# Seven block products in place of eight in the second product of a graph layer, with its left side turned ahead

## What was changed

The 16 row blocks are taken as 8 pairs (i, i + 8), and the 16 tiles of the inner dimension and the 512 columns of z are each cut in two halves. Each pair is then a 2 x 2 by 2 x 2 block product, made by seven block products of 8 tiles x 3 passes x 256 columns (Strassen's scheme in Winograd's form). VectorE makes four sums of blocks of adj a pair (`side_sum`, each 128x1024), seven low parts of the same size (`side_low`), and adds each of the seven results into its quarter of x (`add_product`); PSUM banks go on collecting from one product to the next, so that a result is added where it serves two quarters. ScalarE makes seven high parts (`side_high`) and most of the normalising. The sums on the side of z are made once, by GpSimd (`z_difference`), while the first product runs its last eleven panels.

The rows of adj are no longer turned in the second product. During those same eleven panels all 16 row blocks are loaded in strips by halves of 512 KB, turned on VectorE, and stored turned in HBM (`scratch`); the second product loads its blocks from there. A half takes four loads and eight stores. VectorE does the turns in order with its other work, at the places that `HALVES` gives. The loads of the second product wait until all stores are done.

```diff
-    REST = [3, 2, 1] + list(range(NR - 1, G - 1, -1))
-
-    MADE = list(range(NR, NB)) + [0] + REST
-    GROUPS = [3, 0, 2, 1]
+    REST = [4, 5, 6, 7, 8, 1, 9, 2, 10, 3, 11]
+    H = D // 2
+    HK = NB // 2
+    PAIRS = NB // 2
+
+    KK = [4, 5, 6, 7, 0, 1, 2, 3]
+    ON_FLY = 5
+    B11, T1, T2, T3, T4, B21, B22 = range(7)
+
+    TURNED = [m for i in range(PAIRS) for m in (i, i + HK)]
+    HALVES = [10, 3, 2, 3, 2, 3, 2, 3, 2, 2]
+
+    PRODUCTS = [("a11", B11), ("s1", T1), ("s2", T2), ("s4", B22), ("s3", T3), ("a12", B21), ("a22", T4)]
+    RING = 4
...
+    scratch = nc.dram_tensor("turned_rows", [NB, P, NB, P], F32, kind="Internal").ap()
+    scratch_strips = scratch.rearrange("m (t b) (g s) c -> m s b g t c", b=S, s=NS)
...
-        acc_rest = [ps[:, G + 3], csum, ps[:, G + 2], ps[:, 0]]
-        acc2 = [ps[:, 1], ps[:, 2]]
+        acc_rest = [ps[:, G + 3], csum, ps[:, G + 2]]
+        acc_x = [ps[:, 0, 0:H], ps[:, 1, 0:H]]
+        acc_y, acc_z = ps[:, 2, 0:H], ps[:, 3, 0:H]
...
-            def load_strips(q, j):
+            def load_strips(h):
+                m, e = TURNED[h // 2], h % 2
                 for s in (0, 2, 1, 3):
-                    sp.dma_start(strips[j][S * s:S * s + S], a_strips[q, s]).then_inc(s_row2[j], 16)
+                    sp.dma_start(strips[e][S * s:S * s + S], a_strips[m, s, :, :, 2 * e:2 * e + 2]).then_inc(s_strip[e], 16)
+
+            def keep_turned(h):
+                m, e = TURNED[h // 2], h % 2
+                sp.wait_ge(s_turn, 2 * h + 2)
+                for s in (0, 2, 1, 3):
+                    for g in range(2):
+                        sp.dma_start(scratch_strips[m, s, :, 2 * e + g],
+                                     turned[e][S * s:S * s + S, CB * g:CB * g + CB]).then_inc(s_kept[e], 16)
+
+            def load_side(i, name):
+                e, (row2, half) = i % 2, (int(name[1]) - 1, int(name[2]) - 1)
+                done = {"a11": 1, "a12": 6, "a21": 5, "a22": 7}[name]
+                if i >= 2:
+                    sp.wait_ge(s_mm2, 7 * (i - 2) + done)
+                    if name in ("a11", "a22"):
+                        sp.wait_ge(s_sum, 4 * (i - 2) + 4)
+                sp.dma_start(side_f[e][name], scratch[i + HK * row2, :, HK * half:HK * half + HK]).then_inc(s_raw[name][e], 16)
...
+            sp.wait_ge(s_tc, chunk_at(NB))
+            for h in range(2):
+                load_strips(h)
+            for h in range(2 * NB):
+                keep_turned(h)
+                if h + 2 < 2 * NB:
+                    load_strips(h + 2)
+            for e in range(2):
+                sp.wait_ge(s_kept[e], 128 * NB)
+            for name in ("a11", "a21", "a22"):
+                load_side(0, name)
+            sp.wait_ge(s_u8, 1)
+            load_side(0, "a12")
+            load_x(0)
...
+                    z_difference(c, T1, half_of(z_top, 1), half_of(z_top, 0), ALU.subtract)
+                if bottom:
+                    pool.wait_ge(s_zb, c + 1)
+                    z_difference(c, T3, half_of(z_bot, 1), half_of(z_top, 1), ALU.subtract)
+                    pool.wait_ge(s_zd, 4 * c + 2)
+                    z_difference(c, T2, z_part(c, T3, 1, 1, False)[:, 0], half_of(z_top, 0), ALU.add)
+                    pool.wait_ge(s_zd, 4 * c + 3)
+                    z_difference(c, T4, half_of(z_bot, 0), z_part(c, T2, 1, 1, False)[:, 0], ALU.subtract)
...
-            def multiply2(q, j, ready=lambda i: None):
-                for i, g in enumerate(GROUPS):
-                    ready(i)
-                    pe.wait_ge(s_lo2, NC * q + i + 1)
-                    for t in range(CB):
-                        last = passes(acc2[j], w_hi2(j)[:, CB * g + t], w2_lo[j][:, CB * g + t],
-                                      z_tile(g, 0, t), z_tile(g, 1, t),
-                                      i == 0 and t == 0, i == NC - 1 and t == CB - 1)
+            def multiply2(i, s):
+                j, (_, b) = 7 * i + s, PRODUCTS[s]
+                acc = (acc_x[i % 2], acc_z, acc_x[i % 2], acc_z, acc_x[i % 2], acc_y, acc_x[i % 2])[s]
+                seen = (7 * (i - 1), 7 * (i - 1) + 4, 7 * i + 1, 7 * i + 2, 7 * i + 3, 7 * (i - 1) + 6, 7 * i + 5)[s]
+                pe.wait_ge(s_lo2, j + 1)
+                if seen > 0:
+                    pe.wait_ge(s_c, seen)
+                hi, lo = ring[j % RING], low_of(j)
+                for c in range(HK):
+                    if i == 0 and c == HK - 1:
+                        pe.wait_ge(s_zl, 4 * c + (1 if b == B11 else 2 if b == T1 else 3 if b in (B21, B22) else 4))
+                    last = passes(acc, hi[:, KK[c]], lo[:, KK[c]], z_part(c, b, 1, 0)[:, 0], z_part(c, b, 1, 1)[:, 0],
+                                  s in (0, 1, 5) and c == 0, c == HK - 1, s in (2, 3, 4, 6))
...
+            pe.wait_ge(s_zl, 4 * HK - 4)
+            for i in range(PAIRS):
+                for s in range(7):
+                    multiply2(i, s)
...
+            def side_high(j):
+                i, name = j // 7, PRODUCTS[j % 7][0]
+                if j >= RING:
+                    act.wait_ge(s_mm2, j - RING + 1)
+                elif j < 2:
+                    act.wait_ge(s_mm, len(REST) - 1)
+                else:
+                    act.wait_ge(s_u8, 1)
+                if name in SUMS:
+                    act.wait_ge(s_sum, 4 * i + SUMS.index(name) + 1)
+                else:
+                    act.wait_ge(s_raw[name][i % 2], 16 * (i // 2 + 1))
+                nc.scalar.activation(ring[j % RING], raw_of(j), ACT.Copy).then_inc(s_hi2, 1)
...
+            def turn(h):
+                e = h % 2
+                dve.wait_ge(s_strip[e], 64 * (h // 2 + 1))
+                if h >= 2:
+                    dve.wait_ge(s_kept[e], 128 * (h // 2))
+                for g in range(2):
+                    nc.vector.transpose(turned[e][:, CB * g:CB * g + CB].rearrange("p t (q u) -> p u t q", u=NS),
+                                        strips[e][:, :, g].rearrange("p u (t b) -> p u t b", b=S)).then_inc(s_turn, 1)
...
+            turn_some(4)
             rest_low(1)
-            z_low(0, acc_last[0])
-            z_low(1, acc_last[1])
+            turn_some(HALVES[0] - 4)
...
+            for n in range(len(HALVES) - 1):
+                turn_some(1)
+                if n == 0:
+                    rest_low(3)
+                elif n >= 2:
+                    rest_low(n + 2)
+                z_after(n)
+                turn_some(HALVES[n + 1] - 1)
...
+            def add_product(i, s):
+                e, j = i % 2, 7 * i + s
+                r, h = ((0, 0), (1, 1), (0, 1), (0, 1), (1, 1), (0, 0), (1, 0))[s]
+                acc = (acc_x[e], acc_z, acc_x[e], acc_z, acc_x[e], acc_y, acc_x[e])[s]
+                if s == 0:
+                    dve.wait_ge(s_x2[e], 32 * (i // 2 + 1))
+                before = {3: 3, 4: 2, 5: 1}.get(s)
+                if before:
+                    dve.wait_ge(s_c, 7 * i + before)
+                dve.wait_ge(s_mm2, j + 1)
+                y = xy[e][:, r, h * H:h * H + H]
+                nc.vector.tensor_tensor(y, acc, y, ALU.add).then_inc(s_c, 1)
...
+            for i in range(PAIRS):
+                for s in range(7):
+                    add_product(i, s)
+                    if 1 <= s <= 4 and i + 1 < PAIRS:
+                        side_sum(i + 1, s - 1)
+                    if s >= 5:
+                        statistics(2 * i + s - 5)
+                    side_low(7 * i + s + RING)
```

More of the change, by code:

```diff
@@ L105, in build @@
[L105 to L121, removed]
+        SLOT = HK * P * F
+        strips = [at(f"strips{e}", [P, NS, 2, P], F32, early_at + e * SLOT) for e in range(2)]
+        turned = [at(f"turned{e}", [P, 2 * CB, P], F32, early_at + (2 + e) * SLOT) for e in range(2)]
+        zs_at = early_at + 4 * SLOT
@@ new lines, in build, with z_part @@
+        z_top = at("z_top", [P, D], F32, zs_at)[:]
+        z_bot = at("z_bot", [P, D], F32, zs_at + D * F)[:]
+        ze_at = zs_at + 2 * D * F
+        w_next = at("w_next", [P, NB, P], F32R, ze_at)
+        Z_PLACE = [2, 3, 4, 1, 0]
+        z_early, z_early_r = [at(f"z_early{name}", [P, ON_FLY, 3, CB, P], dt, ze_at)
+                              for name, dt in (("", F32), ("_r", F32R))]
+        assert ze_at + ON_FLY * 3 * CB * P * F <= place[0]
+        def z_part(c, b, n, h, rounded=True):
+            if c < ON_FLY and b in (B11, B21, B22):
+                q = (B11, B21, B22).index(b)
+                of = (z_early_r if rounded else z_early)[:, Z_PLACE[c], q:q + n]
+                return of.rearrange("p n (h a) c -> p n h a c", h=2)[:, :, h]
+            if c < ON_FLY:
+                p, q = REST[c], b - T1
+            elif b in (T2, T3, T4):
+                p, q = KK[c] + HK, b - T2
+            else:
+                p, q = KK[c], (B11, T1, B21, B22).index(b)
+            of = (store_lo if rounded else store)[:, CB * q:CB * q + CB * n, p - 1]
+            return of.rearrange("p (n h a) c -> p n h a c", n=n, h=2)[:, :, h]
@@ new lines, in build @@
```

(126 more changed lines are left out.)

255 lines of the change are left out of this document (133 added, 122 removed).

## What the kernel has to compute

```python
def reference(x, adj):                      # x: 2048 x 512, adj: 2048 x 2048, float32
    def adjacent_mat(adj):
        adj = adj + jnp.eye(adj.shape[0], dtype=adj.dtype)
        deg = jnp.sum(adj, axis=1)
        dinv = jnp.where(deg > 0, deg ** (-0.5), 0.0).astype(adj.dtype)
        return dinv[:, None] * adj * dinv[None, :]
    y = adj @ adjacent_mat((adj + adj.T) * 0.5)      # here both coefficients are adj
    y = y @ x
    return _layernorm(x + y, axis=-1)
```

## Where the time went without the edit

| | |
|---|---|
| Time, median of 3 runs | 404.34 us (403.95 to 404.68) |
| Profiled execution, span | 402.7 us |
| TensorE (PE) busy | 392.7 us, 97% |
| TensorE weight loads (PEld) | 326.3 us, 81% |
| VectorE (DVE) busy | 241.9 us, 60% |
| ScalarE (ACT) busy | 116.4 us, 29% |
| HBM read, written | 41.94 MB, 4.19 MB |
| Transpose of 128x512 on DVE (L848) | 1070 ns each, 64 of them |
| Low part of 128x512 on DVE (L854) | 680 ns each |
| High part of 128x512 on ACT (L699) | 631 ns each |
| PE busy after 390.0 us | 7.00 us, the last 12.70 us of the span |

### Its profile

How to read it: one execution, slowest core, us unless ns; L and a number is a source line. 1 busy time by engine, 2 the same in 40 slices (tenths; PEclk the granted TensorE clock), 3 DMA queues, 4 the chain that set the end, 5 groups by cost and what they waited for, 6 DMA issues and landing times.

```text
span 402.7 us, 5561 instructions
## 1 busy us (share of the span) xinstructions
PE 392.7 (97%) x1881; PEld 326.3 (81%) x1881; DVE 241.9 (60%) x472; ACT 116.4 (29%) x202; POOL 52.9 (13%) x92
## 2 busy tenths in 40 slices
PE   8999999999999999999999999999999999999994
PEld 7777887878888888888888888888888888888883
DVE  0687889863533532222663367777778777877742
ACT  1555445541343422211122212222222222221200
POOL 1155665631000000000000000000000000000000
PEclk9999999999999999999999999999999999999998
DMA  7999765430036761172322455555565566545300
GB/s 233 341 339 346 224 191 157 141 121 2 0 84 155 176 137 38 39 158 52 105 54 53 115 138 144 145 136 142 144 153 138 152 156 156 153 131 145 91 26 26
DMA packets 68481, 54.76 MB, mean 136 GB/s; under 512 B 3696, under 2 KB 56816, under 8 KB 68464
## 3 DMA queue, kind: packets, MB, share of 16 engines
q1 hardware_dynamic: 68464, 54.54, 50.9%
HBM read 41.94 MB, written 4.19 MB: 115 GB/s over the span
## 4 chain that ended last, share of the span: by engine, by line
issue 73%; PE 23%; DVE 2%; POOL 2%; POOLq 0%; DVEq 0%
PE ps L426 4%; PE ps L428 4%; PE ps L427 4%; PE ps L462 4%; PE ps L470 2%; PE ps L432 2%; POOL rstd L417 1%; DVE lots_s L718 1%; PE ps L443 1%; PE ps L453 0%; DVE store L718 0%; PE ps L483 0%; DVE col_acc L742 0%; DVE c_lo L748 0%; DVE u_lo L775 0%
## 5 line engine op out<-in xcount | busy, mean ns | idle before, releaser
L699 ACT ACTIVATE w_hi<-store 128x512 fp32r<-128x512 f32 x64 | 39.8, 631 | 122.9 <-DVE store L848 122.9
L426 PE MATMUL ps<-u_hi,w_hi 128*128 128x512 f32 x176 | 69.6, 396 | 0.0
L428 PE MATMUL ps<-u_hi,store_lo 128*128 128x512 f32 x176 | 68.5, 389 | 0.0
L427 PE MATMUL ps<-u_lo,w_hi 128*128 128x512 f32 x176 | 68.5, 389 | 0.0
L848 DVE STREAM_TRANSPOSE store<-store 128x512 f32<-128x512 f32 x64 | 65.4, 1070 | 0.0
L790 DVE SCALAR_TENSOR_TENSOR z_raw<-ps,dinv_half,z_raw 128x512 fp32r<-128x512 f32 x16 | 11.9, 750 | 73.2 <-ACT z_raw L645 73.2
L426 PE MATMUL ps<-z,w_hi 128*128 128x512 f32 x128 | 49.8, 389 | 0.0
L427 PE MATMUL ps<-z,w_hi 128*128 128x512 f32 x128 | 49.8, 389 | 0.0
L428 PE MATMUL ps<-z,store_lo 128*128 128x512 f32 x128 | 49.8, 389 | 0.0
L426 PE MATMUL ps<-store_lo,w_hi 128*128 128x512 f32 x128 | 49.8, 389 | 0.0
L427 PE MATMUL ps<-store_lo,w_hi 128*128 128x512 f32 x128 | 49.8, 389 | 0.0
(11 more groups left out here) (88 smaller groups left out, 562.5 us busy)
## 6 DMA issues: line engine op xcount, KB each, us to landing
store<-adj SPq DMA_DIRECT2D x71, 256.0 KB, 4.4
u_x<-x SPq DMA_DIRECT2D x16, 256.0 KB, 4.5
z<-z_raw SPq DMA_DIRECT2D x32, 128.0 KB, 2.4
store_lo<-z_raw SPq DMA_DIRECT2D x32, 128.0 KB, 2.3
x_res<-x SPq DMA_DIRECT2D x16, 256.0 KB, 2.6
out<-y_out SPq DMA_DIRECT2D x16, 256.0 KB, 2.0
lots_s<-adj SPq DMA_DIRECT2D x13, 256.0 KB, 4.3
col_slot<-adj SPq DMA_DIRECT2D x6, 448.0 KB, 7.1
```

What stands on the lines that cost most here:

```text
L426: nc.tensor.matmul(out_, hi, mov_hi, start=first, stop=False)
L427: nc.tensor.matmul(out_, hi, mov_lo, start=False, stop=False)
L428: return nc.tensor.matmul(out_, lo, mov_hi, start=False, stop=last)
L699: nc.scalar.activation(w_hi2(j)[:, CB * g:CB * g + CB], turned[j][:, CB * g:CB * g + CB], ACT.Copy).then_inc(s_hi2, 1)
```

## Expected

TensorE was taken to bound the second product, its start now delayed by the turning, with SyncE's issuing at 150 us. Start at 262 + product 156 + about 5 for the end is 423; predicted 422 us, range 400 to 440.

## Measured

New time over old: 1.258, so slower.

The kernel with the change takes 508.27 us (507.93 to 509.88, 4 runs) where the one before takes 404.14 us on the same chip: 1.258 times as long, 95% interval 1.256 to 1.260. That is 104 us slower, and 86 us over the prediction.

A forecast was written before the change was run, and what follows sets the result against it.

The forecast's parts named there:

- The price of an issue: Turning ahead, SyncE: twelve transfers a half, 0.72 us for 512 pieces, 0.35 for 128; 4.7 us a half, 150 in all.
- The bound by bytes: Turning ahead: 32 halves of 1.05 MB in 512-byte pieces at no more than 255 GB/s; 4.1 us a half, 132 us.
- The turns in line with the panels' low parts: First product: VectorE does turns in line with low parts, so panels wait; second product starts likely at 262 us, before 223.
- The pace of short matmuls: Second product: 1,344 matmuls of 256 columns at 0.113 to 0.12 us each, 152 to 161 us, 13 to 22 less.
- VectorE in the second product: Low parts, sums and additions take 18 to 19 us a pair against PE's 19 to 20; may cut gain a little.
- The way to the other side: Loads and stores overlap better, turning hides under eleven panels, second product starts near 228, kernel about 390 us; faster chance 0.17.

## Afterwards

### Why the prediction was wrong

The side was right (slower), the size was not: 422 us (its terms add up to 423) with a range to 440, against 508.3 us.

The main cause of the loss is the turning ahead, and of its size the issuing of transfers. With the turning left out and all else kept, the kernel took 395.8 us; with it, 508.3. SyncE issued eight stores and four strip loads a half back to back, 6.4 to 6.65 us of them, while the 16 DMA engines were 59% busy at some 155 GB/s. With one store a half in place of eight, all bytes still moved, the kernel took 431.5 us. With the eight small stores on a second engine's queue a half took 4.4 us in place of 6.7, as long as that engine had little else to do.

Point by point:

- **The price of an issue: the step that failed.** The prediction took 4.7 us a half, 150 us in all, from 0.35 us for a transfer of 128 pieces and, by a line through two rows, 0.47 us for one of 256. Its row for 128 pieces was a load of 2 KB pieces to all partitions. Measured: 0.47 to 0.50 us for the stores from 32 partitions at a time and 0.64 for the strip loads. The line in the number of pieces does not hold for these: a store of 32 pieces of 4 KB took 0.50 us too. Twelve of them make 6.4 to 6.65 us, and from the first strip load (101.3 us) to the last store (320.1 us) SyncE needed 219 us in place of 150: 69 of the 86 us. The second product started at 333.9 us in place of the likely 262, 72 us later.
- **The bound by bytes was not the one that bound.** 255 GB/s and 4.1 us a half were forecast. With one store for each half the pace was 4.3 us at 246 GB/s, but with the DMA engines 80% busy, and the same in another order with them 73% busy. A way of 8.5 us through each of two pairs of buffers, which the prediction did not count, gives 4.2 us as well; the runs do not tell the two apart.
- **The turns in line with the panels' low parts.** The mechanism was seen: PE waited 84.8 us for low parts. But the order alone only moves the waits. With the turns spread evenly and nothing else changed the kernel took 509.2 us; with one store a half, the even spread together with low parts made by GpSimd and earlier loads took 431.9 us, where it was 431.5 without them.
- **The pace of short matmuls.** 0.113 to 0.12 us was forecast, 0.120 measured, so seven eighths of the columns took 0.120 / 0.1133 = 1.06 times as long each: 161 us at the full pace. The second product took 167.4 us and not 156. The other 6 us are in its first pair: its first matmuls, after a gap, ran at half the clock (0.213 us apart), and PE waited 2.5 us for VectorE's first addition, which stood in line behind parts of z and a low part. This is 11 us of the miss. The last 7 us after the last matmul, where 5 were forecast, are the rest.
- **VectorE in the second product** was busy for 17.1 of 20 us and, after the first pair, held nothing up, as forecast. The parts that the prediction names come to 17.3 us a pair by its own scale, not to 18 to 19.
- **The way to the other side**, turning hidden and 390 us, was too good even without any turning (395.8 us), but its sign was right: with one store a half, low parts made by GpSimd, seven halves turned in the second product, and the first strips loaded 13 us earlier, the kernel took 400.6 us, 0.9% under the kernel before (0.7 to 1.1%).

What stays open: whether bytes, or the way through two buffers, hold a half at 4.3 us once the issues are out of the way. That the weight load is the floor under the pace of short matmuls (0.112 us with 192 and with 128 columns at the full clock) was argued and not shown by changing the load. Why the clock did not come back with 128 columns is open too.

### What to carry to other kernels

A transfer cost its issuing engine 0.3 to 0.8 us here, whether it carried 64 KB or 512 KB; before moving data ahead in many small transfers, multiply the count by the price of the same shape on one queue, and look for a layout that lets a single transfer carry all partitions. Work that is moved off the critical engine has to fit under what is left ahead of it in issues, in bytes, in the time of one way through its buffers over their number, and in the order of every engine that shares the line; where it doesn't, a part of it is better left in the later stage. Fewer columns by a scheme of fewer products pay only if half a matmul takes half the time: here 256 columns took 0.120 us and 512 took 0.227, so an eighth less arithmetic was 7% less of the second product at the full pace, and 2.2% of the kernel at best.

### What the runs showed of the hardware that was not expected

- The issue of a transfer from or to 32 partitions took 0.50 us with 32 pieces of 4 KB as with 128 pieces of 512 bytes; a store of 512 KB over all 128 partitions took 0.33 to 0.60 us. With the transfers at 246 GB/s, four strip loads of 256 pieces each took up to 3.28 us in the lines above, where they took 2.57 at 155 GB/s.
- Matmuls of 256, 192 and 128 float32r columns, each with its own load, started 0.120, 0.112 and 0.112 us apart at the full clock, and 0.213 us apart at the low one with 256 as with 128.
- After one gap of 2.5 to 3.0 us the granted clock fell to 0.50 with all three lengths. With 256 and 192 columns it was back at the full level 6 and 7 us after the end of the gap; with 128 columns it stayed at 0.50 for the 276 us of matmuls that were left, though PE issued without a gap, which made that kernel, in its one execution, 119 us longer than with 256 columns.
